# A four-layer graph network on 2,048 nodes: sums finished bank by bank, neighbour sums between lookups, and an attention apply in bfloat16 parts

## The diff under test

A new `propagate_by_bank` runs the first tiles across all banks and the rest bank by bank, each bank closed before the next begins; the first, third and last layers' sums use it, and the code behind them is reordered to take a bank at a time. The neighbours are weighted and summed between the degree lookups, which start one tile later, and the bias is added to the features there, so that two operations per tile become one. Two more block sums go ahead of the slot rows and one behind each of the next two. The attention's apply uses bfloat16 parts: GpSimd splits XW once and copies each pass's attention to a high part, VectorE subtracts the low part, and three bfloat16 products replace each float32 one, two passes behind the sums. The last layer's self part moves to two places in its propagate.

```diff
+        gH, gL = [at(0, U, BF16), at(2, U, BF16), at(4, U, BF16)], [at(6, U, BF16), at(36, U, BF16), at(38, U, BF16)]
+        XWh, XWl = tiles(at(60, N, BF16)), tiles(at(32, N, BF16))
...
+            pool.wait_ge(s_xwg, 16 * T)
+            pool.wait_ge(*reached("slots_low3"))
+            link(nc.gpsimd.tensor_copy(XWh, XWC))
+            nc.gpsimd.tensor_tensor(XWl, XWC, XWh, ALU.subtract).then_inc(raises("sorted_features_split"), 1)
+            pool.wait_ge(*reached("sorted_features_split"))
+            for v in range(T * H):
+                pool.wait_ge(s_gm, v + 1)
+                if v >= 3:
+                    pool.wait_ge(s_gacc, v - 2)
+                nc.gpsimd.tensor_copy(gH[v % 3], gZ[v % 3]).then_inc(s_gh, 1)
...
+            def propagate_by_bank(layer, outer, split, landed=None, low=s_xl, after=None, turn=None, closing=None):
+
+                def product(k, n, lhs, src, first):
+                    return nc.tensor.matmul(ACC[:, bank(n)], lhs[:, k, :], src[:, k, bank(n)], start=first,
+                                            stop=k == T - 1 and lhs is XSl and not closing, skip_group_check=bool(closing))
+                parts = ((XSh, ATh), (XSh, ATl), (XSl, ATh))
+                for k in range(outer):
+                    if k % TPB == 0:
+                        pe.wait_ge(low, split + k // TPB)
+                    if landed:
+                        pe.wait_ge(landed[k], 16)
+                    for lhs, src in parts:
+                        for n in range(NB):
+                            product(k, n, lhs, src, k == 0 and lhs is XSh and src is ATh)
+                    if after:
+                        after(k)
+                pe.wait_ge(low, split + NB - 1)
+                for n in range(NB):
+                    for k in range(outer, T):
+                        if landed and n == 0:
+                            pe.wait_ge(landed[k], 16)
+                        for lhs, src in parts:
+                            ins = product(k, n, lhs, src, False)
+                    if closing:
+                        ins = closing(n)
+                    ins.then_inc(s_sb, 1)
+                    if n >= 1:
+                        turn(n - 1)
+                turn(NB - 1)
...
-                if k == 3:
+                if k == 4:
                     pe.wait_ge(*reached("degree_parts"))
-                if 3 <= k < 3 + LOOKUPS:
-                    degrees_looked_up(k - 3)
+                if 4 <= k < 4 + LOOKUPS:
+                    degrees_looked_up(k - 4)
...
-            propagate(last_closes=False, split=1, low=s_sl, after=lookups)
-            for n in range(NB):
+
+            def neighbours_added(n):
                 pe.wait_ge(s_nb, n + 1)
-                for t in range(n * TPB, (n + 1) * TPB):
+                for t in bank_tiles(n):
                     ins = nc.tensor.matmul(ACC[:, t * P:(t + 1) * P], G4[:, t, 0, :], ident[:, :],
                                            start=False, stop=t % TPB == TPB - 1, skip_group_check=True)
-                ins.then_inc(s_sb, 1)
-                turn_bank(1, n, W2)
+                return ins
+
+            propagate_by_bank(1, T - TPB, split=1, low=s_sl, after=lookups, closing=neighbours_added,
+                              turn=lambda n: turn_bank(1, n, W2))
...
-            block_sums(9)
+            for k in range(9, 12):
+                block_sums(k)
             for c in range(H, 2 * H):
                 pe.wait_ge(*reached(f"slots_added{c - H}"))
                 slot_rows(c)
-            for k in range(10, T):
+                block_sums(c + 10)
+            for k in range(14, T):
...
-                pe.wait_ge(s_gm, v + 1)
-                if v == 0:
-                    pe.wait_ge(s_xwg, 16 * T)
-                for n in range(UB):
-                    ins = nc.tensor.matmul(ACC[:, ih * U + n * BANK:ih * U + (n + 1) * BANK], XWC[:, j, :],
-                                           gZ[v % 3][:, n * BANK:(n + 1) * BANK], start=(j == 0), stop=(j == T - 1))
+                pe.wait_ge(s_gl, v + 1)
+                for lhs, part in ((XWh, gH), (XWl, gH), (XWh, gL)):
+                    for n in range(UB):
+                        ins = nc.tensor.matmul(ACC[:, ih * U + n * BANK:ih * U + (n + 1) * BANK], lhs[:, j, :],
+                                               part[v % 3][:, n * BANK:(n + 1) * BANK],
+                                               start=j == 0 and lhs is XWh and part is gH, stop=j == T - 1 and part is gL)
...
-                    if v >= 1:
-                        attention_apply(v - 1)
+                    if v >= 2:
+                        attention_apply(v - 2)
+            attention_apply(T * H - 2)
...
-            propagate(landed=s_nat, split=NB + 1).then_inc(raises("sums2"), 1)
-            for n in range(NB):
-                turn_bank(2, n)
-
-
-            def self_part():
-                pe.wait_ge(s_nrm, 3 * NB)
-                transposes(WRK, lambda t: XC[:, t, :]).then_inc(raises("x3T"), 1)
-                pe.wait_ge(*reached("x3T_copied"))
-                by_tile(WRK, tile_of(XTf), WSELF).then_inc(raises("self3"), 1)
-
-            propagate(split=2 * NB + 1, midway=self_part).then_inc(raises("sums3"), 1)
-            pe.wait_ge(*reached("x3_added"))
-            for n in range(NB):
+            propagate_by_bank(2, T - TPB, split=NB + 1, landed=s_nat, turn=lambda n: turn_bank(2, n))
+
+            def self_part(k):
+                if k == T // 2 - 2:
+                    pe.wait_ge(s_nrm, 3 * NB)
+                    transposes(WRK, lambda t: XC[:, t, :]).then_inc(raises("x3T"), 1)
+                if k == T // 2 - 1:
+                    pe.wait_ge(*reached("x3T_copied"))
+                    by_tile(WRK, tile_of(XTf), WSELF).then_inc(raises("self3"), 1)
+
+            def turn_sums3(n):
+                if n == 0:
+                    pe.wait_ge(*reached("x3_added"))
                 turn_bank(3, n, WNEIGH[:, :])
+
+            propagate_by_bank(3, T // 2, split=2 * NB + 1, after=self_part, turn=turn_sums3)
...
-                    act.wait_ge(s_gacc, v - 2)
+                    act.wait_ge(s_gl, v - 2)
...
+            for n in range(NB + 2):
+                if n < NB:
+                    act.wait_ge(s_sb, NB + n + 1)
+                    sums_bank(2, n)
+                if 1 <= n <= NB:
+                    rstd(2, n - 1, TA[:, rows_of(n - 1), :], TB[:, rows_of(n - 1), :])
+                if n >= 2:
+                    x3_high(n - 2)
...
+                link(tt(W4[:, rows_of(n), :], S4[:, rows_of(n), :],
+                        DEGREE_OF.rearrange("p (t m) -> p t m", t=T)[:, rows_of(n), :], ALU.mult))
...
+            link(tt(XC[:, :, :], XC[:, :, :], each(B2), ALU.add))
+            lane_one_hot(0)
+            lane_one_hot(1)
+            for i in range(LOOKUPS):
+                if i + 2 < LOOKUPS:
+                    lane_one_hot(i + 2)
+                degrees_picked(i)
+                if i % 2 == 1:
+                    neighbours(i // 2)
...
-                    ins = stt(LS[:, i, :], WRK[:, t * P:(t + 1) * P], c_("d2")[:, t:t + 1], XC[:, t, :], ALU.mult, ALU.add)
-                link(ins)
-                for i, t in enumerate(bank_tiles(n)):
-                    ins = add_rows(t, LS[:, i, :], LS[:, i, :], 1.0, B2)
+                    ins = add_rows(t, LS[:, i, :], WRK[:, t * P:(t + 1) * P], c_("d2")[:, t:t + 1], XC[:, t, :])
...
+            def attention_low(v):
+                dve.wait_ge(s_gh, v + 1)
+                if v >= 3:
+                    dve.wait_ge(s_gacc, v - 2)
+                tt(gL[v % 3], gZ[v % 3], gH[v % 3], ALU.subtract).then_inc(s_gl, 1)
+
             for v in range(T * H):
                 z = gZ[v % 3]
                 dve.wait_ge(s_ln, v + 1)
                 dve.wait_ge(s_gz, v + 1)
                 stt(z, gE, -87.0, z, ALU.max, ALU.subtract).then_inc(s_gx, 1)
+                if v >= 1:
+                    attention_low(v - 1)
                 dve.wait_ge(s_ge, v + 1)
                 stt(z, WRK[:, (v % 2) * U:(v % 2) * U + U], 0.0, z, ALU.not_equal, ALU.mult).then_inc(s_gm, 1)
+            attention_low(T * H - 1)
...
-            dve.wait_ge(s_gacc, T * H)
-            for n in range(NB):
+            for n in range(NB):
+                if n % UB == 0:
+                    dve.wait_ge(s_gacc, T * H - H + n // UB + 1)
...
-                normalise(2, n, ta)
-                dve.wait_ge(s_xh, 2 * NB + n + 1)
-                tt(XSl[:, rows_of(n), :], XC[:, rows_of(n), :], XSh[:, rows_of(n), :], ALU.subtract).then_inc(s_xl, 1)
-
+                if n >= 1:
+                    normalise(2, n - 1, TA[:, rows_of(n - 1), :])
+                if n >= 2:
+                    x3_low(n - 2)
+            x3_low(NB - 2)
+            normalise(2, NB - 1, TA[:, rows_of(NB - 1), :])
+            x3_low(NB - 1)
```

(28 more changed lines are left out.)

## What the kernel has to compute

```python
def reference(x, adj, ...):          # x 2048 x 128, adj 2048 x 2048, float32
    x = layernorm(x + L0(x, adj)); x = layernorm(x + L1(x, adj))
    x = layernorm(x + L2(x, adj)); x = layernorm(x + L3(x, adj))
    return x
def L0(x, A):                        # graph of A and of the 4 nearest neighbours
    z = leaky(lap_mul(A, x) @ W1 + b1)
    S = exp(-distance(z, z) / 2), kept where the rank in its row is under 4, else 0
    return lap_mul(S + A, x) @ W2 + b2     # lap_mul(A, x) = d * (A @ (d * x)), d = 1/sqrt(row sums)
def L2(X, A):
    XW = X @ W; s_col = XW @ a[0, :128]; s_row = XW @ a[0, 128:]
    den = exp(leaky_relu(s_row[:, None] + s_col[None, :], 0.01))
    num = A @ den
    att = where(num != 0, den / num, 0)
    return A @ (att @ XW)
def L3(h, adj):
    return h @ W_self + (adj @ h / max(row sums, 1)) @ W_neigh
```

## Where the time went without the edit

| what | value |
|---|---|
| median of three runs | 932.79 us |
| the profiled execution's own time | 929.27 us |
| span of the profile | 927.2 us |
| TensorE matmuls busy | 721.2 us (78%) |
| VectorE busy | 562.7 us (61%) |
| ScalarE busy | 409.1 us (44%) |
| GpSimd busy | 111.5 us (12%) |
| mean granted TensorE clock | 0.881 of full speed |
| second propagate and end of the first layer | 235.0 to 323.2 us |
| attention passes of the third layer | 642.0 to 806.3 us |
| third layer's last propagate, hand-over, last layer | 809.8 to 927.2 us |

### Its profile

One profiled execution on the slowest core, in us unless ns is written; L12 is line 12 of the kernel. 1 busy time (PEld: TensorE's weight loads), 2 busy tenths in 40 slices (PEclk: granted clock), 3 DMA queues, 4 the chain that ended last, 5 costly groups with the idle time before them and its releaser, 6 DMA issues.

```text
span 927.2 us, 9667 instructions
## 1 busy us (share of the span) xinstructions
PE 721.2 (78%) x3397; PEld 369.6 (40%) x3441; DVE 562.7 (61%) x948; ACT 409.1 (44%) x639; POOL 111.5 (12%) x143
## 2 busy tenths in 40 slices
PE   4557966996895256999998084766999999898994
PEld 3543432332343232444445064332444444343452
DVE  3792045999556858887886867895554454500404
ACT  5881041000221227777774356734666566502304
POOL 1000001777200000000000211761000000000000
PEclk9897977998898568999999565777999999999898
DMA  7759700111000000000000012980000000494001
GB/s 280 288 240 418 290 1 5 52 54 51 21 2 0 6 3 0 1 1 0 1 1 1 0 47 69 422 318 8 1 1 1 0 1 1 185 422 164 1 1 46
DMA packets 20690, 78.84 MB, mean 85 GB/s; under 512 B 2976, under 2 KB 10144, under 8 KB 12448
## 3 DMA queue, kind: packets, MB, share of 16 engines
q1 hardware_dynamic: 15776, 56.17, 15.5%
q0 software_dynamic: 4864, 22.03, 6.4%
HBM read 58.26 MB, written 19.92 MB: 84 GB/s over the span
## 4 chain that ended last, share of the span: by engine, by line
PE 60%; DVE 20%; ACT 7%; issue 5%; DVEq 0%; DMA 0%; SPq 0%; ACTq 0%
PE PS L488 19%; PE PS L887 8%; DVE arena L1268 6%; PE PS L903 6%; ACT arena L944 6%; PE PS L729 6%; PE PS L703 4%; PE PS L569 3%; PE PS L718 3%; DVE arena L1345 2%; DVE arena L1344 2%; DVE arena L1274 2%; PE PS L796 2%; PE PS L882 1%; PE PS L707 1%
## 5 line engine op out<-in xcount | busy, mean ns | idle before, releaser
L944 ACT ACTIVATE arena<-PS 128x1024 f32<-128x1024 f32 (+7 forms) x85 | 76.5, 916 | 274.9 <-PE PS L488 107.4
L488 PE MATMUL PS<-AT,arena 128*128 128x512 bf16 x748 | 173.0, 390 | 27.7 <-DVE arena L1268 26.7
L944 ACT ACTIVATE arena<-arena 128x1024 f32<-128x1024 f32 (+18 forms) x128 | 117.6, 920 | 111.5 <-DVE arena L1271 88.2
L488 PEld LDWEIGHTS PS<-AT,arena 128*128 128x128 bf16 x768 | 75.9, 100 | 119.7 <-issue 31.8
L944 ACT ACTIVATE arena<-arena,S 128x128 f32<-128x128 f32 (+1 forms) x116 | 84.1, 726 | 23.8 <-DVE S L1271 17.0
L887 PE MATMUL PS<-AT,arena 128*128 x369 | 86.5, 382 | 0.3 <-issue 0.2
L1268 DVE TENSOR_TENSOR arena<-PS,arena 128x1024 f32<-128x1024 f32 (+8 forms) x56 | 62.4, 1124 | 27.6 <-ACT arena L944 17.1
L1274 DVE SCALAR_TENSOR_TENSOR arena<-arena 128x1024 f32<-128x1024 f32 (+3 forms) x51 | 59.2, 1160 | 26.5 <-ACT arena L944 26.1
L569 PE MATMUL PS<-arena 128*128 128x512 f32 x128 | 60.6, 617 | 11.3 <-DVE arena L1268 9.4
L416 POOL DMA_INDIRECT arena<-in_x_dram,arena x64 | 61.6, 962 | 45.5 <-DVE arena L1345 26.6
L729 PE MATMUL PS<-arena 128*128 128x512 f32 x128 | 60.3, 592 | 1.0 <-DVE arena L1274 1.0
(11 more groups left out here) (225 smaller groups left out, 977.1 us busy)
## 6 DMA issues: line engine op xcount, KB each, us to landing
arena<-in_adj_dram SPq DMA_DIRECT2D x16, 1024.0 KB, 8.2
adjacency_transposed<-AT SPq DMA_DIRECT2D x16, 1024.0 KB, 15.6
AT<-adjacency_transposed SPq DMA_DIRECT2D x16, 1024.0 KB, 20.9
arena<-in_x_dram,arena POOLq DMA_INDIRECT x64, 2.5
features<-XC SPq DMA_DIRECT2D x1, 1024.0 KB, 5.0
weighted_features<-arena SPq DMA_DIRECT2D x1, 1024.0 KB, 5.1
out_dram<-XC SPq DMA_DIRECT2D x4, 256.0 KB, 2.3
AT<-adjacency_transposed,arena POOLq DMA_INDIRECT x16, 13.3
```

Source lines behind the costliest of these rows:

```text
L488: ins = nc.tensor.matmul(ACC[:, bank(n)], lhs[:, k, :], src[:, k, bank(n)], start=first and lhs is XSh and src is ATh, stop=last and lhs i ...
L944: return nc.scalar.activation(out_, in_, func, **kw)
```

## On the chip

New time over old: 0.9534, so faster.

| what | before | after |
|---|---|---|
| median | 931.20 us (929.26 to 933.20, 4 runs) | 887.97 us (886.49 to 889.03, 4 runs) |
| ratio, 95% interval | | 0.9534 (0.9504 to 0.9564) |
| the profiled execution's own time, its span | 929.27, 927.2 us | 889.03, 887.3 us |
| TensorE, VectorE, GpSimd busy | 721.2, 562.7, 111.5 us | 701.7, 604.6, 166.6 us |
| mean granted TensorE clock | 0.881 | 0.888 |

A forecast was written before the change was run, and what follows sets the result against it. TensorE or its hand-over with VectorE and ScalarE was taken to set the time; five stretches (17.5, 4.5, 4, 6, 9.6) summed to 41.6 us, taking 932.8 to 891 us, between 874 and 910.

The forecast's parts named there:

- the neighbour sums left the first layer's tail: First layer: neighbour sums move among the lookups, scale-adds fuse, bank 0 starts sooner; about 17.5 us less.
- the first bank's earlier start: First layer: bank 0 starts about 5 us sooner, because it closes before banks 1 to 3 are multiplied.
- Attention loop: Attention passes: six bfloat16 products replace the float32 apply; 7 us less, 3 back, so 4 us less.
- the pass: Attention loop: a pass falls from about 4.9 to 4.7 us, with copy, subtraction and masking at 4.8 us.
- the start and end: Attention loop: the feature split and the longer last pass give 3 us back.
- The rival that would have made the kernel slower: Attention loop: GpSimd's copy cannot overlap VectorE's two-input operations; pass 6.6 us, kernel 949 us; chance of slower 0.03.
- Its copy of 2.9 us: Attention loop, slower case: GpSimd's copy in each pass was taken as 2.9 us.
- Block sums: Ahead of the attention loop: four of six trailing groups fill earlier waits, VectorE's chain ends last; 4.5 us less.
- Hand-over to the last layer: Third layer's hand-over: a pause about 4 us shorter, and perhaps the lost clock; 6 us less.
- Last layer: Kernel's end: three banks finishing under the products, 7.7 us, and the self part's stall, 1.9; 9.6 us less.
- three banks finish under the products: Last layer: three banks finish while products still run, 7.7 us less.
- the self part's saved wait: Last layer: the self part no longer stalls for its copy, 1.9 us less.

## Looking back

### Why the prediction was right, point by point

The forecast was 891 us, between 874 and 910; the kernel takes 887.97 us. Five terms made the sum; three had the right size, and the other two missed in opposite directions, 5.5 us too small and 3.4 too large. That the total came within 3 us of the forecast is in part luck.

**Main cause: the neighbour sums left the first layer's tail.** The forecast said that the four VectorE sums of 4.5 us move to where VectorE idled between lookups, that the bias costs one operation less per tile, and that the first bank starts sooner: 17.5 us. The stage went from 88.1 to 70.5 us, 17.6 less, the largest part of the 39.9 us between the two profiled executions. With the banks no longer closed one by one, but the sums left between the lookups, the layer lost only 4.4 us (74.9 against 70.5), so the sums' move and the fused bias alone took it from 88.1 to 74.9. Of that, two sums are 9.0 us and the four scale-adds 4.5 by their rows before the change; no run took the fused bias alone. With the sums put back behind the lookups the kernel took 906.82 us, 18.9 us more. This is more than the move gains by itself: with early closing and late sums the layer took 90.6 us, longer than the 88.1 of before, because a bank is turned only after the next is closed and VectorE waited 3.88 us twice. The mechanism was right; only the first bank's earlier start was a little less than forecast, 4.0 us and not 5.

**Attention loop: the mechanism was right, the term was too small (4 us forecast, 9.5 measured).** The step that failed is the pass, taken as 4.7 us instead of 4.9 because copy, subtraction and masking in a row were put at 4.8 us, with the GpSimd copy bounded at 2.3 us from a 128-column operation of 0.29 us. The copy of 1,024 columns takes 1.04 us, so that row is 3.5 us, and TensorE sets the pass: 4.37 us in the run with half the copy, where it was busy in all of the 48.0 us from 714 to 762. The average pass went from 4.97 to 4.62 us, which over the 29 passes from the third on is 10.1 us, and the start and end gave back 0.6, not 3. With the float32 apply put back a pass takes 4.97 us again and the kernel 900.24. The rival that would have made the kernel slower, a copy that cannot run beside VectorE's difference of two SBUF inputs, is real in its mechanism: alone they take 1.04 and 1.22 us, together one of them shows up to 2.10. Its copy of 2.9 us came from no row; at a third of that the collision costs about 0.1 us a pass at most. With the copy cut to half (0.61 us), which also takes the collision away, the loop took 155.7 us instead of 158.3, ordinary passes fell from 4.47 to 4.37 us, and the kernel took 884.59 us, 3.4 less. The Trainium skill, "SBUF — State Buffer", section "Who interferes with whom", says that a VectorE instruction with two SBUF inputs contends with a GpSimd instruction that reads SBUF, and calls the port pair that they share an exclusive lock. The trace agrees to within 0.15 us: the difference that began 0.92 us before the copy's end took 1.99 us, where a full wait and its own 1.22 us would be 2.14.

**Block sums: 4.5 us forecast, 4.5 measured.** VectorE's chain of slots ran unchanged, and its step that takes the block sums no longer waited for ScalarE's copy of them (4.54 us of idle before, none after). No run took this part alone; it is read from the two traces.

**Hand-over to the last layer: 6 us forecast, 5.8 found.** The pause of the products became 4.1 us shorter (7.8 to 3.7), as forecast, but two turns of 0.44 us now stand between the products of the propagate, so that propagate and hand-over gained 3.2. The next 49 products took 10.74 us instead of 13.30, at a granted clock of 1.00 instead of half of that in the first microseconds (0.78 on average over 858 to 872 us).

**Last layer: 9.6 us forecast, 6.2 measured (without that clock gain).** The failing step is that three banks finish under the products. Only the first does. The third's turn is issued behind the fourth's products, so VectorE waits 3.75 us for it, and the second's last operation stands behind the third's sums in the program's order and starts 2.3 us after the last product. The tail is 11.0 us and not 9 (16.7 before). And the self part's saved wait (1.97 us) was nearly paid back by two turns of about 0.9 us that now stand between the products. With the last two propagates over all four banks the kernel took 897.48 us, 9.5 more, and from the third layer's last propagate to the end it needed 116.6 us against 117.4 before the change and 105.4 in the changed kernel: the new order of the other engines' work gained 0.8 us alone, and closing early on top of it the rest. What closing early would gain in the old order was not run.

**Not forecast: 3.4 us of clock.** In the third layer's logits stage, from the logits to the first rank mask, the same 30 matmuls were granted 0.50 of full speed all through in the changed kernel's profile, and 0.77 on average before; the stage took 13.4 us instead of 10.0. The profiles of all five experiments have it at 9.6 to 10.0 us again, so it belongs to that execution, not to the change; part of the gap between 39.9 us by the spans and 43.2 us by the medians may be this.

### What to carry to other kernels

Before moving work, ask which engine idles where: here 18.7 us of vector work held up the first bank by about 2 us when it stood between the lookups, and cost 20 us in the layer when it stood behind them again. Closing accumulations bank by bank pays when the work behind a bank is ready to follow; read in the program's order which bank's hand-over is issued before the last products, since with a lag of one bank the last two banks' sums, and the last operation of the one before them, remain in the tail. When a part of the sum is bounded from a much smaller row, an eightfold extrapolation is the weakest term.

### What the runs showed of the hardware

GpSimd's copy from float32 to bfloat16 took 0.61 us for 512 columns, 1.04 for 1,024 and 1.89 for 2,048; its subtraction of 2,048 columns took 4.07 us, and a VectorE difference that began while it ran took 2.18 us instead of 1.22. A copy of 1.04 us and a VectorE operation of 1.22 us with two SBUF inputs took 2.11 and 2.13 us together in the two passes shown, nearly their sum. And the moment at which TensorE's clock rose from 1.2 to 2.4 GHz behind a quiet stretch was not the same in every execution: in six of the seven profiles the logits stage took 9.6 to 10.0 us, in one 13.4, with the same instructions, which is more than some of the differences sought here.
